# Loading the input in pairs of token tiles in a fused layer kernel

## The diff under test

The loads of two neighbouring token tiles (t even, and t + 1) become one load of 2 MB into two neighbouring slots of the ring, with one semaphore. It is recorded at stage 0 of the even tile, and reads and writes both slots. Stage 0 of the odd tile records nothing. Source rows are 8 KB per token in both forms; in the joint load each partition receives the row of one token of each tile.

```diff
-    d_x = nc.dram_tensor("x", [T_TOK, D], F32, kind="ExternalInput").ap()
+    d_x_t = nc.dram_tensor("x", [T_TOK, D], F32, kind="ExternalInput")
+    d_x = d_x_t.ap()
...
         if stage == 0:
-            dma("Q", xt[:, :], d_x[t * 128:(t + 1) * 128, :], f"QX{t % 4}",
-                reads=xr, writes=xr)
+            if t % 2 == 0:
+                xr2 = xtile_res(t) + xtile_res(t + 1)
+                dst2 = pool2[:, (t % 4) * 4096:(t % 4) * 4096 + 8192]
+                src2 = bass.AP(d_x_t, t * 128 * D,
+                               [[D, 128], [128 * D, 2], [1, D]])
+                dma("Q", dst2.bitcast(F32), src2, f"QX{t % 4}",
+                    reads=xr2, writes=xr2)
```

## The program it belongs to

```python
x = L0_attn_x                          # (8, 2048, 2048) float32, one sequence per core
xn = _layernorm(x, axis=-1)
# attention-like branch
h = _layernorm(xn, ln1_w, ln1_b) @ in_w + in_b
y = _ssm_heads(h.reshape(B_, T_, 16, 128), A, Bm, Cm, Dm) @ out_w + out_b
r = xn + y
m = gelu(_layernorm(r, ln2_w, ln2_b) @ w1 + b1) @ w2 + b2
# expert branch: 8 experts of rank 128, top 2
logits = xn / norm(xn) @ router_w
combine = top-2 weights of softmax(logits)
e = sum over experts of combine[:, e] * (xn @ Wa[e] @ Wb[e])
out = x + (r + m) + e
```

## The kernel as it stood

| | |
|---|---|
| time, median of 3 runs | 3454.44 us (3384.69 to 3598.1) |
| time of the profiled execution | 3122.63 us |
| span of its slowest core | 3120.8 us |
| spans of the 8 cores | 3088.4 to 3120.8 us |
| PE busy | 2801.6 us, 90% of the span |
| DVE, ACT, POOL busy | 25%, 20%, 6% |
| granted TensorE clock, mean | 0.956 |
| loads of x into the ring | 16, of 1024 KB, median 11.3 us from issue to landing (5.8 to 24.2 us) |
| loads of `in_w` tiles | 48, of 512 KB, median 6.2 us |
| chain that ended last | PE 83%, DMA 6%, of which pool<-x 2% |

### Profiler output for the unedited kernel

How to read it: one execution, slowest core, us unless ns; L and a number is a source line. 1 busy time by engine, 2 the same in 40 slices (tenths; PEclk the granted TensorE clock), 3 DMA queues, 4 the chain that set the end, 5 groups by cost and what they waited for, 6 DMA issues and landing times.

```text
span 3120.8 us, 35049 instructions; the slowest of 8 cores (3088.4 to 3120.8 us)
## 1 busy us (share of the span) xinstructions
PE 2801.6 (90%) x13552; PEld 1269.6 (41%) x13552; DVE 766.3 (25%) x1141; ACT 631.2 (20%) x901; POOL 173.7 (6%) x333
## 2 busy tenths in 40 slices
PE   1368988887999899999999999999999999999983
PEld 1233433332444344434444444444444444444432
DVE  3431125554111262021031030030130130120234
ACT  4666655453000431100100101101101001001000
POOL 1000000000000000000000000000000000000000
PEclk9979989999999899999999999999999999999995
DMA  8624421211322022310411311311311312312267
GB/s 184 156 42 71 70 51 29 39 31 31 81 34 34 11 38 41 61 28 15 67 27 21 61 28 28 54 27 28 55 28 31 50 27 34 48 28 40 36 194 256
DMA packets 56097, 172.77 MB, mean 55 GB/s; under 512 B 7296, under 2 KB 11648, under 8 KB 49280
## 3 DMA queue, kind: packets, MB, share of 16 engines
q0 software_dynamic: 45856, 132.71, 24.9%
q1 hardware_dynamic: 10080, 37.83, 3.6%
HBM read 261.26 MB, written 20.97 MB: 90 GB/s over the span
## 4 chain that ended last, share of the span: by engine, by line
PE 83%; DMA 6%; issue 3%; DVE 3%; ACT 3%; POOL 1%; DVEq 0%; ACTq 0%; POOLq 0%; SPq 0%
PE pt_a L1064 14%; PE pt_b L1064 14%; PE pt_a L1107 13%; PE pt_b L1107 13%; PE pt_a L505 4%; PE pt_a L906 4%; PE pt_b L906 4%; PE pt_b L505 4%; PE pt_b L839 3%; DMA pool<-w 3%; DMA pool<-x 2%; PE pt_b L1005 2%; PE pt_a L1005 2%; DVE pool L1164 1%; DMA pool<-in_w_p 1%
## 5 line engine op out<-in xcount | busy, mean ns | idle before, releaser
L1107 PE MATMUL pt_a<-pool 128*128 128x512 bf16 x2048 | 468.0, 385 | 27.4 <-DMA pool<-w 27.2
L1107 PE MATMUL pt_b<-pool 128*128 128x512 bf16 x2048 | 452.5, 379 | 0.0
L1064 PE MATMUL pt_a<-bufB,pool 128*128 128x512 bf16 x2048 | 448.6, 380 | 4.0 <-DMA pool<-w_p 4.0
L1123 DVE TENSOR_TENSOR bufA<-pt_a,bufA 128x2048 bf16<-128x2048 f32 x64 | 146.7, 2291 | 1237.3 <-PE pt_a L1107 1072.3
L1064 PE MATMUL pt_b<-bufB,pool 128*128 128x512 bf16 x2048 | 447.2, 379 | 0.0
L1107 PEld LDWEIGHTS pt_a<-pool 128*128 128x128 bf16 x2048 | 198.8, 99 | 287.7 <-issue 63.3
L1072 ACT ACTIVATE pool<-pt_a,b_c 128x2048 bf16<-128x2048 f32 x32 | 63.0, 1968 | 1194.4 <-PE pt_a L1064 1194.4
L1064 PEld LDWEIGHTS pt_a<-bufB,pool 128*128 128x128 bf16 x2048 | 200.5, 98 | 247.2 <-issue 6.8
L1064 PEld LDWEIGHTS pt_b<-bufB,pool 128*128 128x128 bf16 x2048 | 200.5, 98 | 241.6
L1107 PEld LDWEIGHTS pt_b<-pool 128*128 128x128 bf16 x2048 | 199.8, 98 | 243.1 <-issue 3.4
L1123 DVE TENSOR_TENSOR bufA<-pt_b,bufA 128x2048 bf16<-128x2048 f32 x64 | 146.7, 2291 | 304.0 <-PE pt_b L1107 258.5
(11 more groups left out here) (167 smaller groups left out, 1978.5 us busy)
## 6 DMA issues: line engine op xcount, KB each, us to landing
pool<-w_p POOLq DMA_DIRECT2D x64, 512.0 KB, 5.2
pool<-w POOLq DMA_DIRECT2D x128, 256.0 KB, 10.8
pool<-in_w_p POOLq DMA_DIRECT2D x48, 512.0 KB, 6.2
pool<-x SPq DMA_DIRECT2D x16, 1024.0 KB, 11.3
out<-pool SPq DMA_DIRECT2D x12, 1024.0 KB, 4.0
pool<-out_w_p POOLq DMA_DIRECT2D x16, 512.0 KB, 5.1
bufB<-x POOLq DMA_DIRECT2D x8, 1024.0 KB, 23.8
pool<-x POOLq DMA_DIRECT2D x8, 1024.0 KB, 12.2
```

The costliest lines, as they stand in the source:

```text
L1064: mk.emit("T", lambda e, mh=mh, k=k, g=g, sl=sl: e.matmul(pt[mh % 2][:, g * SEG:(g + 1) * SEG], sl[:, k * 128:(k + 1) * 128], bufB[:, k * ...
L1107: stop=stop: e.matmul(pt[ml % 2][:, g * SEG:(g + 1) * SEG], sl[:, ml * 128:(ml + 1) * 128], pool2[:, khl * D + g * SEG:khl * D + (g + 1) * ...
L1123: mk.emit("V", lambda e, m=m, ml=ml: e.tensor_tensor(bufA[:, m * D:(m + 1) * D], pt[ml % 2][:, :], bufA[:, m * D:(m + 1) * D], ALU.add), r ...
```

## Expected

The first 120 us or so were taken as bound by a loop of transfer and ScalarE work over four input tiles, not TensorE. Four pairs at 8 us and two at 4 us gave +40 us, hence 3492 us, range 3405 to 3590 us.

## Timing with the edit

Run time went up by 1.3%.

The changed kernel is slower by 1.28%: the ratio of its time to that of the kernel before is 1.0128, with a 95% interval of 1.0106 to 1.0150. Its median is 3156.23 us in 10 runs, beside 3142.43 us in 10 runs of the kernel before. In some executions of either kernel the cores of one die take longer at a lower granted clock (0.84 to 0.85 in the one of 3520.28 us), and the ratio leaves them out: it compares nine executions of 3152 to 3171 us with five of before of 3108 to 3122 us. Their means differ by 39.9 us, and the median of the five is 3118.8 us. The other five times of before are 3163 to 3598 us, the three that were known ahead of the change among them.

The account below looks back on a forecast made before the run.

Parts of the forecast that it names:

- the level: Whole kernel: forecast time of 3492 us, slower by 1.1%, most of the range's width being the spread of times before.
- Later issue: Ring of input tiles: joint load leaves only after the odd normalization, 82.63 against 78.45 us, about 4.2 us later.
- Longer wait for the even tile: Ring of input tiles: even tile waits for 2.1 MB, about 15 us against 11 before, about 4 us more.
- Four pairs at 8 us, then two at 4 us: Input loads: pairs 4-5 to 10-11 lose 32 us; last two, beside the first projection, 4 us each; sum +40 us.
- The rival, that bytes alone bind and the joint load saves: Input loop: odd tile comes earlier, saving perhaps 4 us a pair, 3434 us; no chance of its own given.
- The rival, 15 us a pair in series and a lost clock: Input loop and starved TensorE: whole 15 us per pair plus lost clock, about 3540 us; slower by over 2%, chance 0.22.

## Afterwards

### Why the prediction was right about the loss and wrong about the time

**The cause.** The kernel got slower because one joint load gives up the overlap of transfer and work in a ring of only four tiles. The load of the even tile is not sent until the odd tile in the neighbouring slot has been used, and the even tile is not seen until the odd one has landed. Loading and normalizing then take turns: while tiles 4 to 11 come in, two tiles take 26 to 34 us in place of 21 to 24, and the first projection ran unbroken 40.1 us later (median of the cores; 39.9 us in the mean times). With two loads of 1 MB but both waits, this start was 41.0 us late; with only the even load held back until both slots were free, 16.1 us; with only the landing joined (each load sent when its own slot was free, one semaphore for both), 31.4 us. So the landing is the larger part, and the size of the transfer is none of it that can be seen.

**The step that failed: the level.** The prediction put the kernel at 3492 us, by adding about 40 us to the median of three times, 3454 us, with 3405 to 3590 us as its range. The kernel took 3156 us. The term of the sum that was wrong is the time of the kernel before: five executions measured later took 3108 to 3122 us, median 3118.8 us, 336 us below the 3454 us that was used. Adding the same 40 us to it gives 3159 us. The profiled execution of before had taken 3122.63 us, far below the lowest of the three times (3384.69), and all the rows of the argument were read from it. The three times spread by 6%, while the cores of the profiled execution lay within 1.1% of each other. Those were two signs against the three times, and 3122.63 + 40 = 3163 us was a level at least as likely. A range that was to hold both levels had to reach down to it.

**The size, as a ratio.** The prediction said slower by 1.1%; measured were 1.28% (1.06% to 1.50%). Its 40 us are 1.28% of the lower level.

**Later issue, about 4.2 us.** The prediction held that the joint load must wait for the odd tile's normalization too. This held: after the change the odd normalization ended 4.2 us after the even one, and the load left 0.1 us behind it. From landing to the next free slot the work took 15 us in place of 11.

**Longer wait for the even tile, about 4 us.** The prediction held that an even tile waits for the bytes of both. Of the six waits for x on the chain after the change (16.5, 11.2, 13.3, 18.2, 8.2 and 10.5 us) all but the fifth have a counterpart on the chain before (9.9, 10.9, 11.1, 12.8 and 7.4 us). The means are 13.9 and 10.4 us: +3.5 us. That the mean fits is in part luck. The single waits grew by 6.6, 0.3, 2.2, 5.4 and 3.1 us, and the reason given, bytes at 176 to 185 GB/s, was only roughly right: the DMA engines moved 223 to 252 GB/s during three of these waits.

**Four pairs at 8 us, then two at 4 us.** The sum held, and the parts were uneven. On the slowest cores the slots come free 5.3, 16.1, 20.5 and 26.9 us late for tiles 4-5 to 10-11, and 36.9 and 37.1 us late for the last two pairs: the pair after 10-11 was sent at 161.1 us, where before tile 12's slot came free at 124.2 us. The first 5.3 us are the later issue of tiles 4-5, and the next four cycles grew by 10.7, 4.5, 6.4 and 10.0 us, against 8 predicted for each pair. The 36.9 us hold the later issue of tiles 12-13 too (work of 15.4 us in place of 10.8 us after the landing before it); without it they are 32.3 us (32 predicted), and the last two pairs have 8.4 us (8 predicted), with 3.1 us of it in the last wait. The row cited for these two pairs, a DMA share of 0.01 in 160 to 180 us, did not bear on them: the last load of x before the change had left at 151.5 us and landed at 160.8 us, and the share was 0.52 and 0.51 in the two stretches of 20 us ahead of that row.

**The rival, that bytes alone bind and the joint load saves.** It fell. The DMA share looked like saturation before (0.80 and 0.98 in two stretches of 11 us), yet it sank to 0.33 and 0.25 for 15 us of each cycle once the loads came in pairs. A busy transfer stage was still a loop of waits. The Trainium skill, "DMA: Bandwidth & Descriptors", section "Rules for kernel authors", advises to coalesce many small transfers and, for the most bandwidth, to move at least 1 MiB in each DMA. The loads of x were at that size already, and here doubling it in form alone moved the start of the unbroken projection by less than the cores' scatter (248.5 against 247.6 us). The same section of the Trainium skill advises to issue a DMA early and to wait on its semaphore late. This case agrees: the change did the reverse of both, and each cost time by itself (16.1 and 31.4 us).

**The rival, 15 us a pair in series and a lost clock.** It fell too. A cycle grew by 4.5 to 10.7 us and not by 15. From the landing of the last tiles that had to be waited for to the unbroken projection it took 55.3 us before and 55.8 us after on the slowest cores, so that a lower clock in that stretch cost 0.5 us at most.

### What to carry to other kernels

Before joining two loads, count how many of them the buffer holds. In a ring of four tiles a joint load halves the number of slots that can be freed and filled by themselves. Look also at the order in which the consumer works: here ScalarE took the first pass over a new tile before the last pass over the tile two places earlier, so that neither slot of the pair at hand came free before the next pair landed. Cost the joint load as two waits: how much later the last slot of the group comes free, and how much later the first tile is seen; the traces give both, and here the second cost more when each was tried alone (31.4 against 16.1 us). And check that the times given for a kernel agree with its profiled execution before a forecast in microseconds rests on them.

### What the hardware showed

One core's DMA engines moved 167 to 186 GB/s with a share of 0.80 to 0.94 in several stretches of the head of the kernel before, and 252, 235 and 223 GB/s in the bursts of the changed kernel (shares of 0.94, 0.95 and 1.02, as the profile counts them), while all cores ran the same program. Other stretches of before lie between (199 GB/s at 0.99 and 219 GB/s at 0.98). A high share thus did not mean that the engines moved all that they could: at the same 0.94 it was 186 GB/s in 20 to 40 us before and 252 GB/s after. The traces don't say whether the mix with the weight loads, the memory or the timing between cores made the difference.

The granted clock of TensorE was a mean of 0.67 from 140 to 200 us before, and 0.59 from 180 to 220 us after, between its two levels (1.2 and 2.4 GHz are 0.5 and 1.0). Ahead of that it had been 1.00 in both, with TensorE busy 4.7 and 9.0 us in the two stretches of 20 us from 100 to 140 us before, and 2.2 us in 140 to 160 us after, where 0.79 followed in 160 to 180 us with TensorE busy 12.2 us. With unbroken matmuls it rose again: 0.94 in 200 to 240 us and 1.00 in 240 to 280 us before, 0.83 in 240 to 260 us and 1.00 in 260 to 280 us after. The first group of 32 matmuls of the unbroken projection took 9.75 us before and 9.65 us after on core 0, against 7.07 us later, so that the clock added nothing to the difference there.
